# Reductions for the l2 norms, a layer norm scaled out of PSUM, a split input cast and new order tables in a Macaron transformer kernel

## The edit

`MASKED` and the rotary tables change sign and scale, and the masks and tables stand for minus two times the refined norm. The sum of squares is scaled by ScalarE as it squares, written beside a constant floor, and the clamp is a maximum over the two. ScalarE's Exp writes the root three times behind it; a product over the four values and a sum with minus three times the root give the refined norm (times minus two). The feed-forward layer's unshifted columns also pass TensorE into PSUM; the statistics and the scaling read PSUM, both on VectorE, as does the addition of epsilon. The input cast is made by ScalarE for the upper 64 rows and by VectorE for the lower 64, and the low halves are waited for only by the third product. The table loads of ScalarE are parts of their own. The order tables are new for every part (3 lines of each are shown).

```diff
--- before.py
+++ after.py
@@ -40,7 +41,7 @@
 LF = len(FCH)
 QK_SCALE = 8.0
 EPS = 1e-5
-MASKED = 1e24 * QK_SCALE * 2 ** 10
+MASKED = -0.5e24 * QK_SCALE * 2 ** 10
 HUGE = 3e38
 SQ_UP, R_UP = 2.0 ** 20, 2.0 ** 10
 H2, D2 = 16, 8
...
@@ -63,7 +64,7 @@
     cos, sin = np.cos(freqs).astype(f), np.sin(freqs).astype(f)
     sin[:, :DH // 2] *= f(-1.0)
     inv = (f(1.0) / scale).astype(f)
-    scale, inv = scale * f(-QK_SCALE * R_UP), inv * f(R_UP)
+    scale, inv = scale * f(0.5 * QK_SCALE * R_UP), inv * f(-0.5 * R_UP)
     tabs = np.stack([cos * scale, sin * scale, cos * inv, sin * inv], 1)
     return np.ascontiguousarray(tabs.reshape(TPS, P, 4, DH).transpose(1, 0, 2, 3)).astype(f)
...
@@ -118,138 +119,144 @@
 PIPELINE = {
-    TPS: ([0.000000, 17.226648, 34.684349, 51.977936, 69.281698, 86.736850, 104.225415, 121.479575, 138.961547,
+    TPS: ([0.000000, 17.662767, 35.426753, 52.881272, 70.680311, 88.258773, 105.674612, 123.314125, 141.086859,
...
+        ("xn", 0): {"DVE": 61.524332},
...
+        ("gelu_table", 0): {"ACT": 53.155918},
+        ("exp_table", 0): {"ACT": 38.107963},
...
...
@@ -360,8 +367,8 @@
         sq = sb("sq", [P, 2, CH])
         qk = sb("qk", [P, 2, 4, CH])
         swap = sb("swap", [P, 2, CH])
-        ss, ssm, ln_ss, root, step_a, step_b = [sb(n, [P, 2, HEADS]) for n in (
-            "ss", "ssm", "ln_ss", "root", "step_a", "step_b")]
+        ss, cube, last_two = sb("ss", [P, 2, HEADS, 2]), sb("cube", [P, 2, HEADS, 4]), sb("last_two", [P, 2, HEADS, 2])
+        ln_ss = sb("ln_ss", [P, 2, HEADS])
         norms = sb("norms", [P, T, 2, HEADS])
         minus_half = sb("minus_half", [P, 1])
         qT = sb("qT", [P, 2, PAIRS, P])
...
@@ -572,18 +580,12 @@
                     pool.wait_ge(o_free, N_OF * (g + 1))
                     if g >= 2:
                         pool.wait_ge(f_free, N_F * (g - 1))
-                    nc.gpsimd.tensor_copy(hs[:, g % 2, 0:C // 2], h_mid[:, t, 0:C // 2]).then_inc(hs_ready, 1)
                     pool.wait_ge(wf_loaded[l % SLOTS_F], N_WF * (l // SLOTS_F + 1))
                     nc.gpsimd.tensor_tensor(hb[:, g % 2, :], h_mid[:, t, :], b2[:, l % SLOTS_F, :],
                                             ALU.add).then_inc(hb_ready, 1)
                 elif part == "stats":
-                    pool.wait_ge(fmv_ready, g + 1)
-                    nc.gpsimd.tensor_scalar(fve[:], fmv[:, 1:2], EPS, None, ALU.add).then_inc(fve_ready, 1)
                     pool.wait_ge(fve_ready, g + 1)
                     nc.gpsimd.tensor_tensor(frstd[:], fve[:], minus_half[:], ALU.pow).then_inc(frstd_ready, 1)
-                    pool.wait_ge(frstd_ready, g + 1)
-                    nc.gpsimd.tensor_scalar(hs[:, g % 2, :], hs[:, g % 2, :], fmv[:, 0:1], frstd[:, 0:1],
-                                            ALU.subtract, ALU.mult).then_inc(xn_ready, 1)
             if pads:
                 pool.wait_ge(pad_loaded, pads.N_LOAD)
                 pads.spread(nc.gpsimd).then_inc(pads_ready, 1)
...
@@ -607,21 +609,26 @@
                 l, t = divmod(g, T)
                 if part == "in":
                     act.wait_ge(in_ps, g + 1)
-                    nc.scalar.activation(xs_high[0:64, P * t:P * (t + 1)], QKV[0][0:64, 0:P], ACT.Copy)
-                    nc.scalar.activation(xs_high[64:128, P * t + 1:P * (t + 1) + 1], QKV[0][64:128, 0:P],
+                    nc.scalar.activation(xs_high[0:64, P * t:P * (t + 1)], QKV[0][0:64, 0:P],
                                          ACT.Copy).then_inc(xs_high_ready, 1)
                 elif part == "qkv":
                     if first and g == 0:
                         split_first(k + 2)
                     act.wait_ge(qkv_ps, 6 * g + k + 1)
                     need(act, ss_ready, 4 * g + k - 1)
-                    nc.scalar.activation(sq[:, k % 2, :], QKV[(k + 1) % 2][:, :], ACT.Square).then_inc(sq_ready, 1)
+                    nc.scalar.activation(sq[:, k % 2, :], QKV[(k + 1) % 2][:, :], ACT.Square,
+                                         scale=R_UP).then_inc(sq_ready, 1)
                 elif part == "norm":
                     n, at = slice(NH * k, NH * k + NH), NORMS * g + k + 1
                     act.wait_ge(ssm_ready, at)
-                    nc.scalar.activation(ln_ss[:, n, :], ssm[:, n, :], ACT.Ln).then_inc(ln_ss_ready, 1)
+                    nc.scalar.activation(ln_ss[:, n, :], cube[:, n, :, 0], ACT.Ln).then_inc(ln_ss_ready, 1)
                     act.wait_ge(ln_ss_ready, at)
-                    nc.scalar.activation(root[:, n, :], ln_ss[:, n, :], ACT.Exp, scale=-0.5).then_inc(root_ready, 1)
+                    need(act, norm_ready, at - 1)
+                    nc.scalar.activation(cube[:, n, :, 1:4], ln_ss[:, n, :].unsqueeze(3).broadcast_to(
+                        [P, NH, HEADS, 3]), ACT.Exp, scale=-0.5).then_inc(root_ready, 1)
+                    act.wait_ge(root_ready, 2 * at - 1)
+                    nc.scalar.activation(last_two[:, n, :, 1], cube[:, n, :, 1], ACT.Copy,
+                                         scale=-3.0).then_inc(root_ready, 1)
                 elif part == "rot":
                     act.wait_ge(ta_ps, N_TA * g + k + 1)
                     src = blocks4(TA[:, :])
...
@@ -653,18 +660,22 @@
                     s = l % SLOTS_F
                     nc.scalar.activation(xnT[:], FB[:, 0:P], ACT.Identity, bias=ln_b[:, s:s + 1],
                                          scale=ln_g[:, s:s + 1]).then_inc(f_free, 1)
+                elif part == "gelu_table":
+                    act.preload_act_table_set(GELU)
+                elif part == "exp_table":
+                    act.preload_act_table_set(EXP_AND_LN)
                 elif part == "gate":
                     act.wait_ge(f_ps, N_F * g + GATE + 1)
                     for c, (_, n) in enumerate(FCH):
                         last = nc.scalar.activation(gate[0:n, c, :], FB[0:n, P * c:P * (c + 1)], ACT.Gelu,
                                                     bias=b1[0:n, l % SLOTS_F, 1, c:c + 1])
                     last.then_inc(f_free, 1)
-                    act.preload_act_table_set(EXP_AND_LN)
 
         @block.vector
         def _(dve):
             nc.vector.memset(mn[:, 0:1], 0.0).then_inc(zeroed, 1)
 
+            nc.vector.memset(ss[:, :, :, 1], 1e-24 * SQ_UP)
             nc.vector.memset(kT[:, :, :, 0:WIN], 0.0)
             nc.vector.memset(v_half[0:WIN, :, 0], 0.0)
             dve.wait_ge(zeroed, 1)
...
@@ -686,11 +697,15 @@
             for part, k, g in program_order(T, "DVE"):
                 l, t = divmod(g, T)
                 if part == "in":
+                    dve.wait_ge(in_ps, g + 1)
+                    nc.vector.tensor_copy(xs_high[64:128, P * t + 1:P * (t + 1) + 1],
+                                          QKV[0][64:128, 0:P]).then_inc(xs_half_ready, 1)
+                    dve.wait_ge(xs_half_ready, g + 1)
+                    nc.vector.tensor_tensor(xs_low[64:128, P * t + 1:P * (t + 1) + 1], QKV[0][64:128, 0:P],
+                                            xs_high[64:128, P * t + 1:P * (t + 1) + 1], ALU.subtract)
                     dve.wait_ge(xs_high_ready, g + 1)
-                    for r, col in ((slice(0, 64), P * t), (slice(64, 128), P * t + 1)):
-                        last = nc.vector.tensor_tensor(xs_low[r, col:col + P], QKV[0][r, 0:P], xs_high[r, col:col + P],
-                                                       ALU.subtract)
-                    last.then_inc(xs_ready, 1)
+                    nc.vector.tensor_tensor(xs_low[0:64, P * t:P * (t + 1)], QKV[0][0:64, 0:P],
+                                            xs_high[0:64, P * t:P * (t + 1)], ALU.subtract).then_inc(xs_ready, 1)
                 elif part == "rotate":
                     if first and g == 0:
                         split_first(k + 2)
...
@@ -719,24 +734,18 @@
                     nc.vector.tensor_copy(v[:, g % 2, n, :], heads8(QKV[(k + 1) % 2][:, :])).then_inc(v_ready[k - 4], 1)
                 elif part == "squares":
                     dve.wait_ge(sq_ready, 4 * g + k + 1)
-                    nc.vector.tensor_reduce(ss[:, k // 2, 8 * (k % 2):8 * (k % 2) + 8], heads8(sq[:, k % 2, :]), AX,
+                    nc.vector.tensor_reduce(ss[:, k // 2, 8 * (k % 2):8 * (k % 2) + 8, 0], heads8(sq[:, k % 2, :]), AX,
                                             ALU.add).then_inc(ss_ready, 1)
                 elif part == "norm":
                     n = slice(NH * k, NH * k + NH)
                     dve.wait_ge(ss_ready, 4 * g + 2 * NH * (k + 1))
-                    nc.vector.tensor_scalar(ssm[:, n, :], ss[:, n, :], SQ_UP, 1e-24 * SQ_UP, ALU.mult,
-                                            ALU.max).then_inc(ssm_ready, 1)
+                    nc.vector.tensor_reduce(cube[:, n, :, 0], ss[:, n, :, :], AX, ALU.max).then_inc(ssm_ready, 1)
                 elif part == "newton":
-                    n, at = slice(NH * k, NH * k + NH), 2 * (NORMS * g + k)
-                    dve.wait_ge(root_ready, NORMS * g + k + 1)
```

(52 more changed lines are left out.)

133 lines of the change are left out of this document (added).

## What the kernel has to compute

```python
# x: (4, 512, 128)
x = x + 0.5 * ffn_ref(layernorm(x), ...)      # six layers, "f1"
x = x + attn_ref(layernorm(x), ...)           # ALiBi attention
x = x + 0.5 * ffn_ref(layernorm(x), ...)      # the same six layers, "f2"

# ffn_ref
for i in range(6):
    x = attn_layer(shift_tokens(x), Wqkv[i], q_scale[i], k_scale[i], Wo[i]) + x
    x = ffn_layer(shift_tokens(x), ln_g[i], ln_b[i], W1[i], b1[i], W2[i], b2[i]) + x

# shift_tokens: the second 64 columns are taken from the row before
# attn_layer: 16 heads of 64; q = l2norm(q) * qs, k = l2norm(k) * ksc, rotary,
#   windows of 32 rows that also see the window before, softmax(8 * q k^T) v, @ Wo
def l2norm(t):
    return t / jnp.maximum(jnp.linalg.norm(t, axis=-1, keepdims=True), 1e-12)

def ffn_layer(x, g, bln, W1, b1, W2, b2):
    mu = x.mean(-1, keepdims=True)
    var = ((x - mu) ** 2).mean(-1, keepdims=True)
    xn = (x - mu) / jnp.sqrt(var + 1e-05) * g + bln
    a, gate = jnp.split(xn @ W1 + b1, 2, -1)
    return a * jax.nn.gelu(gate, approximate=False) @ W2 + b2
```

## The kernel as it stood

| what | value |
|---|---|
| time, median of 3 | 940.41 us (940.28 to 942.74) |
| profiled execution | 940.08 us, span of the slowest core 938.3 us |
| spans of the cores | 931.1 to 938.3 us |
| PE busy | 817.7 us, 87% |
| DVE busy | 821.2 us, 88% |
| ACT busy | 780.5 us, 83% |
| POOL busy | 680.7 us, 73% |
| chain that ended last, by engine | PE 21%, DVE 9%, POOL 4%, issue 3%, ACT 2% |

### Profiler output for the unedited kernel

The page is one execution under the profiler, slowest core; times in us unless marked ns, Lnnn a source line. Parts: engine busy times, 40 slices in busy tenths (PEclk is TensorE's granted clock), DMA queues, the critical chain, the costliest instruction groups (busy, mean ns, idle before and its releaser), DMA issues. The chain is left out here.

```text
span 938.3 us, 28555 instructions; the slowest of 8 cores (931.1 to 938.3 us)
## 1 busy us (share of the span) xinstructions
PE 817.7 (87%) x9821; PEld 666.9 (71%) x9821; DVE 821.2 (88%) x2974; ACT 780.5 (83%) x2463; POOL 680.7 (73%) x823
## 2 busy tenths in 40 slices
PE   2689999999999999998678846899989998999885
PEld 1478888888888888886546634677777776777674
DVE  5899999999999999995259848999999999999961
ACT  3499999999999999999347834899999999989972
POOL 3789899898998998896210008889888888885750
PEclk9799999999999999999777987999999999999986
DMA  8432332333342343212000027213424243241110
GB/s 210 108 89 52 78 97 75 92 76 85 96 97 66 87 100 78 73 36 52 1 18 1 1 46 182 62 52 97 117 59 106 75 112 80 58 95 53 36 32 7
DMA packets 52682, 68.84 MB, mean 73 GB/s; under 512 B 16829, under 2 KB 37178, under 8 KB 52538
## 3 DMA queue, kind: packets, MB, share of 16 engines
q1 hardware_dynamic: 52538, 67.01, 28.1%
HBM read 35.34 MB, written 0.20 MB: 38 GB/s over the span
## 5 line engine op out<-in xcount | busy, mean ns | idle before, releaser
L639 ACT ACTIVATE f_pr<-f_pr,f_mn 128x96 f32<-128x96 f32 x672 | 242.9, 367 | 4.3 <-DVE f_mn L746 4.3
L548 POOL TENSOR_TENSOR f_qk<-f_qk,f_swap 128x512 f32<-128x512 f32 x168 | 215.3, 1282 | 14.1 <-DVE f_swap L712 14.0
L746 DVE CUSTOM_DVE_ANT_0 f_pr<-f_psS,mask,f_norms 128x96 f32<-128x96 f32 x672 | 176.2, 309 | 2.9 <-PE f_psS L837 2.1
L558 POOL TENSOR_TENSOR f_pr<-f_pr,f_rden 128x384 f32<-128x384 f32 x168 | 138.0, 827 | 29.4 <-DVE f_rden L752 28.4
L817 PE MATMUL f_psQ<-w_high,f_xs_high 128*128 128x512 f32 x252 | 121.0, 480 | 22.8 <-DVE f_swap L712 11.8
L639 ACT ACTIVATION_READ_ACCUMULATOR f_pr<-f_pr,f_mn 128x1 f32 x672 | 129.2, 192 | 0.0
L554 POOL TENSOR_TENSOR f_qk<-f_qk,f_norms 128x512 f32<-128x512 f32 x84 | 87.6, 1042 | 51.0 <-DVE f_norms L738 51.0
L708 DVE TENSOR_TENSOR f_qk<-f_psQ,f_tabs 128x512 f32<-128x512 f32 x168 | 114.7, 683 | 6.8 <-ACT f_sq L618 3.7
L845 PE MATMUL f_psTP<-eye,f_pr 128*96 128x128 f32 x672 | 103.3, 277 | 17.2 <-ACT f_prT L646 13.0
L712 DVE TENSOR_TENSOR f_swap<-f_psQ,f_tabs 128x512 f32<-128x512 f32 x168 | 114.0, 679 | 0.6 <-POOL f_qk L548 0.6
L722 DVE TENSOR_REDUCE f_ss<-f_sq 128x8 f32<-128x512 f32 x168 | 111.6, 666 | 0.0
(11 more groups left out here) (131 smaller groups left out, 1816.7 us busy)
## 6 DMA issues: line engine op xcount, KB each, us to landing
f_v_half<-f_v SPq DMA_DIRECT2D x42, 384.0 KB, 5.1
f_v_half<-f_v SPq DMA_DIRECT2D x42, 256.0 KB, 3.7
f_wstage<-in_L_ffn_Wqkv SPq DMA_DIRECT2D x24, 384.0 KB, 5.3
f_wstage<-in_L_ffn_Wqkv SPq DMA_DIRECT2D x15, 512.0 KB, 6.2
f_wo<-in_L_ffn_Wo SPq DMA_DIRECT2D x12, 512.0 KB, 6.4
f_w<-in_L_ffn_W SPq DMA_DIRECT2D x12, 341.0 KB
f_v_half<-f_v SPq DMA_DIRECT2D x30, 128.0 KB, 2.7
f_qk<-in_L_ffn_Wqkv SPq DMA_DIRECT2D x6, 256.0 KB, 9.1
```

The lines of the kernel that those rows point to most:

```text
L548: nc.gpsimd.tensor_tensor(chunk, chunk, swap[:, k % 2, :], ALU.add).then_inc(rot_ready, 1)
L558: nc.gpsimd.tensor_tensor(group, group, rden[:, 4 * k:4 * k + 4].unsqueeze(2).broadcast_to([P, 4, KEYS]), ALU.mult).then_inc(p_ready, 1)
L639: last = nc.scalar.activation(pr[:, hd, :], pr[:, hd, :], ACT.Exp, scale=-1.0, bias=mn[:, hd:hd + 1], accum_out=row_sum[:, hd:hd + 1])
L746: last = nc.vector.tensor_tensor_reduce(pr[:, hd, :], S[e][:, k % SU * KEYS:(k % SU + 1) * KEYS], const["mask"][:, int(t == 0), :], norms[ ...
```

## Forecast, written ahead of the run

The prediction took VectorE and TensorE as full in the first stage and a three-tile recurrence through GpSimd's feed-forward steps as bounding the second; 0 us and 7 us off 940.4 gave 933.4 us, range 920 to 946.

## Measured

New time over old: 0.994, so faster.

The changed kernel took 935.52 us against 940.35 us on the same chip (medians of four executions each). The ratio is 0.994, 95% interval 0.9918 to 0.9962: 4.8 us less. The profiled execution was the first of the four, 935.06 us; its slowest core spans 933.3 us.

The account below looks back on a forecast made before the run.

Parts of the forecast that it names:

- the step that carried all of it: Second stage: a three-tile recurrence shortens by roughly 2 us, 0.4 us a tile of 18.85; 18 x 0.4 = 7 us gained.
- First stage: 24 tiles with VectorE full: savings on clamp, Newton chain and shift copy cancel against added work; 0 us, plus or minus 5.
- a shorter feed-forward chain: Second stage: the chain loses 0.24 and 0.82 us of GpSimd against some 0.4 us on VectorE.
- an early cast: Second stage: the input cast no longer waits for two ScalarE copies and two subtractions of 288 ns.
- an early table load: Second stage: the GELU table load moves ahead of its wait; no size of its own.
- VectorE's relief: Second stage: two Newton steps a tile lose 0.4 us each, so VectorE falls by about 0.5 us net.
- The way to the slower side: Variance addition and scaling wait on neighbours, 0.3 us on 24 tiles; second stage gains nothing; 947 us; slower overall 0.21.
- The waits of the norms: Norms on VectorE: the 0.4 us surplus is waiting behind two-tensor GpSimd operations; one-tensor reductions should lose it.

## Afterwards

### Why the prediction was right or wrong

The forecast was 933 us in a range of 920 to 946; 935.5 us was measured. The size was nearly right by luck: the step that carried all of it, 7 us in the second stage, was wrong, and the gain came from a place that the forecast had no term for.

The main cause of the measured outcome: the kernel gained where its pipeline drains and not in its steady steps. The last three steps of the first stage fell from 46.1 to 43.6 us, the last two of the second from 35.4 to 32.8 us, the rest behind the last tile from 15.1 to 14.4 us, 5.7 us together, while the steady steps cost 0.9 and 1.6 us more. The forecast had no term for the ends.

- **First stage, right.** The forecast said that VectorE is full there and that what the norms save (0.4 us on the clamp, 0.2 on the Newton chain, 0.1 on a copy) is spent on the input cast, the scaling and the variance addition: 0 us, plus or minus 5. The step went from 17.30 to 17.35 us. By the means of the instructions: -0.38 clamp, -0.09 Newton chain, -0.22 copy, against +0.41 scaling, +0.30 cast, +0.15 addition and +0.01 statistics, together +0.2 us of records, which overlap by nearly 0.1 us each. The scaling, 406 ns and not the 200 assumed, was mis-sized, and the Newton chain saved half of what was said. That VectorE is full shows with the norms of before put back into the changed kernel: 0.90 us more of its own work, 0.98 us more of step, 247 of 250 us busy. It holds in this direction only: with the input cast of before put back VectorE had less work, and the step still rose by 0.18 us, with waits of VectorE for ScalarE that the changed kernel does not have.
- **Second stage, wrong.** The forecast said that a shorter feed-forward chain, an earlier cast and an early table load shorten a recurrence over three tiles, 0.4 us a tile or 7 us. VectorE's relief came, 273.3 to 266.7 us in fifteen steady steps of core 4, 0.44 us a step where 0.5 was forecast, and GpSimd's three steps left the chain; the step rose all the same, 18.97 to 19.07 us. The step that failed is the gain for an early table load. In place of GpSimd and VectorE the chain has ScalarE's own queue, 4.9 us of it without a wait in each tile, and in 34 of 120 tile steps 8.2 us with the table load of 1.28 us in it. Replacing GELU by an identity, without the loads, took 0.36 us off this step in the changed kernel and 0.04 us off that of the kernel before. So the rest of the change does shorten the recurrence, by 0.22 us a tile without the loads (18.93 to 18.71) where 0.4 was forecast, and the load takes more than that back. The forecast counted the load as moved ahead of a wait; where ScalarE's queue has no wait there is nothing to hide it in. How much the norms' added Exp and Copy elements cost this queue was not tested apart.
- **The ends, missing.** On the last tile the way from the residual addition to the transposed norm takes 3.18 us after 3.79 us. That saving of 0.6 us shows in every kernel that has the new norm: 14.3 to 14.5 us behind the last addition, 15.1 us in the three that have the old one. The last steps ahead of it fell only where new norm and new order were together: 43.6 and 32.8 us with both, 46.5 and 35.3 us with the norm alone in the old order, 47.4 and 35.7 us with the old norm in the new order, 46.1 and 35.4 us with neither. The other kernels with new norm and new order (old l2 norms, old cast, no GELU) have 43.5 to 43.9 and 32.7 to 33.9 us. At equal granted clock the ends fell by 1.5 and 1.0 us; the rest of the fall goes with TensorE's clock, a mean of 0.97 and 0.96 in these stretches after 0.94 and 0.91. Which part of the new order shortens these steps wasn't isolated, and whether a new order would do it for the old instructions wasn't run. The start and the stretch between the stages gained 0.6 and 1.5 us in the mean, but single cores of one kernel differ there by 2 to 5 us.
- **The way to the slower side.** The forecast's strongest way to the other side was short VectorE operations that wait on neighbours in fixed orders, 0.3 us on each of 24 tiles, 947 us. The changed kernel escapes it (947 was not reached), but the danger was sized far too small: the changed code in the old order took 984.1 us, with VectorE waiting 0.74 us a tile for GpSimd's root; the feed-forward norm alone in the old order took 974.5 us. With one part undone in the new order the kernel took 980.9 us (the l2 norms), 986.3 us (the feed-forward norm) and 946.8 us (the cast). These are not the worths of the parts. They are what code costs in an order made for another code, and a difference of 4.8 us between two matched pairs can't be divided among parts with them. In the four that took over 970 us TensorE's mean clock in the steady second stage was also 0.94 to 0.96 and not 1.00: at the full clock their steps took 19.35 to 20.11 us, with the clock's falls 20.07 to 21.03 us on average, so 0.6 to 0.9 us of each step goes with the lower clock.
- **The waits of the norms, right as a mechanism.** The forecast read the long clamps and Newton operations as waits behind two-tensor GpSimd operations. In the new order the old clamp took 997 ns on average; one of 1.02 us began inside a GpSimd addition of 1.27 us and ended with it, where the reduction in the same place took 211 ns. By the Trainium skill, page "SBUF — State Buffer", section "Who interferes with whom", the two engines share one port pair, held for a whole instruction, and `tensor_reduce` on trn2 "never contends"; the traces agree, 211 and 184 ns on average, with most of these reductions begun inside a GpSimd operation on two tensors.

### What to carry to other kernels

In a pipeline whose engines are full, cut the span into steady steps and ends before pricing a change: here a shorter latency paid in the ends alone. To shorten the steady steps it has to lie in the loop that closes each of them, and when it does, look for the queue that becomes the loop next. Where every engine runs a fixed, tuned order, a change of instructions and its order are one change; undoing either alone measures the mismatch. On a full VectorE next to a busy GpSimd, a small reduction over one tensor is worth more than its length says, as its time doesn't hang on where it lands.

### What the runs showed of the hardware

- The same 128x32 clamp on VectorE took 593 ns in one order, 750 in another and 997 ns in a third; the reduction that replaces it took 211 ns. In the kernel before, the 128 clamps on 128x16 that began outside any GpSimd operation took 140 to 143 ns on the eight cores, and those begun inside one on two tensors up to 1,916 ns.
- Scaling 128x128 out of PSUM with a mean and a reciprocal root for each row took VectorE 406 ns, where the statistics over the same data took 296 ns and an addition of two tensors of that size 280 ns.
- A table load took ScalarE 1,283 ns each of 84 times, as the Trainium skill has it on its page "ScalarE activation tables: per-element evaluation and per-set limits", section "What a function is on this engine". With all 84 left out, 107.8 us of busy time in each core, the kernel before gained some 3 us and the changed one some 6 (one execution each).
- In the drain of the second stage TensorE's eight accumulating products of the last output projection (16 records) took 3.40 us on the slowest core before and 2.05 us on that of the changed kernel. The granted clock of the two stretches is 0.57 and 1.00, so the first ran mostly at the lower level (1.2 GHz) and the second at the upper. TensorE had been idle for 0.79 us ahead of them in both.
